# Loads and transposes in the order of need, and attention in groups of three query blocks with score tiles of 1536 columns

### Which function is being tuned?

```python
def reference(x, Wq, bq, Wk, bk, Wv, bv, Wo, bo, Wr, U, V, attr, Wa):   # x: (2, 8192, 2048)
    xn = _layernorm(x)
    # attention: b = 2, h = 16, dh = 128, t = 8192
    q = (xn @ Wq + bq).reshape(b, h, t, dh)        # note: no transpose, head h owns rows of q
    k = (xn @ Wk + bk).reshape(b, t, h, dh).transpose(0, 2, 3, 1)
    v = (xn @ Wv + bv).reshape(b, t, h, dh).transpose(0, 2, 1, 3)
    w = softmax(q @ k / sqrt(dh) + causal_mask)
    att = (w @ v).transpose(0, 2, 1, 3).reshape(b, t, h * dh) @ Wo + bo
    # routed block: top 2 of S = 32, rank 16
    sc = xn @ Wr.T
    g = softmax(sc) * top2_mask(sc); g = g / (g.sum(-1) + 1e-08)
    hU = einsum('bth,shr->btsr', xn, U)
    ffn = einsum('bts,btsr,srh->bth', g, hU, V) * (0.9 + 0.2 * (g @ sigmoid(attr @ Wa[0])))
    return x + att + ffn
```

### What was edited?

- GpSimd's loads of the start are put in another order, each behind a wait for an earlier one: x 0 to 3, Wk quarter 0 (once x 1 is there), Wk 1 (once x 3 is there), x 4 to 7 (once Wk 0 is there), Wk 2, Wk 3, the router weights, and Wv quarter by quarter.
- The transposes of the next chunk end two matmul groups before the unit ends (`ng - 2`).
- The small computation of the gate's weights moves from before the first transpose into the matmul groups 3 and 5.
- Attention has groups of three query blocks (or two), `ag`, with 12 units to a tile: 1536 score columns, two buffers of three PSUM banks. The accumulators of a group lie in one bank. A run of units with one key block is a single matmul as before, but is cut where a bank (4 units) ends. `out_tr` comes one tile earlier. On the core that starts at block 0 the groups alternate between the short and the long end.
- The attention result is stored block by block in DRAM (`ac_scr`), since groups of three no longer match the groups of four of the output projection.

```diff
--- before.py
+++ after.py
@@ -84,9 +84,10 @@
         for kind, c, first, m in units:
             ng = 4 * self.sub[c] if kind == "V" else 16
             self.grp0[kind, c] = len(self.groups)
             for i in range(ng):
-                self.groups.append((kind, c, i, range(first + i * m // ng,
-                                                      first + (i + 1) * m // ng)))
+                lo, hi = (min(m, x * m // (ng - 2)) for x in (i, i + 1))
+                self.groups.append((kind, c, i, range(first + lo, first + hi)))
         self.units = [(kind, c) for kind, c, *_ in units]
         self.npg = len(self.groups)
@@ -103,13 +104,25 @@
+        self.nag = -(-self.n // 3)
+        edges = [a + self.n * x // self.nag for x in range(self.nag + 1)]
+        self.ag = [(s, t - s) for s, t in zip(edges, edges[1:])]
+        if a == 0:
+            x = self.ag
+            self.ag = [x[i // 2] if i % 2 == 0 else x[-1 - i // 2] for i in range(len(x))]
+        self.lastag = [max(x for x, (s, nb) in enumerate(self.ag)
+                           if s < s4 + n4 and s4 < s + nb)
+                       for s4, n4 in self.og]
         self.tiles = []
-        for s, nb in self.og:
+        for s, nb in self.ag:
             us = [(k, q) for k in range(s) for q in range(nb)]
             us += [(s + t, q) for t in range(nb) for q in range(t, nb)]
             tiles = []
-            for x in range(0, len(us), 8):
-                part, pieces, tri = us[x:x + 8], [], []
+            for x in range(0, len(us), 12):
+                part, pieces, tri = us[x:x + 12], [], []
                 for y, (k, q) in enumerate(part):
                     if k == s + q:
                         tri.append(128 * y)
@@ -120,11 +133,11 @@
                         pieces.append((128 * y, k, q, 1))
                 tiles.append((128 * len(part), pieces, tri))
             self.tiles.append(tiles)
-        self.tl = [(h, G, i, len(self.tiles[G])) for h in range(H) for G in range(self.ng)
+        self.tl = [(h, G, i, len(self.tiles[G])) for h in range(H) for G in range(self.nag)
                    for i in range(len(self.tiles[G]))]
         self.ntl = len(self.tl)
         self.tph = sum(len(t) for t in self.tiles)
-        self.ngrp = H * self.ng
+        self.ngrp = H * self.nag
         self.lastt = [x for x, (h, G, i, ng) in enumerate(self.tl) if i == ng - 1]
         self.nmask = [0]
...
@@ -242,17 +255,22 @@
         rcp = [e(nc.sbuf_tensor(f"rcp{i}", [128, 4], F32)) for i in range(2)]
         rsm = e(nc.sbuf_tensor("rsm", [128, 8 * NOMAX], F32))
-        acc = [e(nc.psum_tensor(f"acc{i}", [128, 1024], F32)) for i in range(2)]
-        acc_bf = [a.bitcast(BF16) for a in acc]
-        pf = [acc[i // 2][:, (i % 2) * 512:(i % 2 + 1) * 512] for i in range(4)]
-        scp = [e(nc.psum_tensor(f"scp{i}", [128, 1024], F32)) for i in range(2)]
-        scp_bf = [a.bitcast(BF16) for a in scp]
-        spf = [scp[i // 2][:, (i % 2) * 512:(i % 2 + 1) * 512] for i in range(4)]
-        lgp = scp[1]
-        awp = scp[1][:, 512:1024]
+        ps = e(nc.psum_tensor("ps", [128, 4096], F32))
+        ps_bf = ps.bitcast(BF16)
+        pf = [ps[:, i * 512:(i + 1) * 512] for i in range(4)]
+        spf = [ps[:, (4 + i) * 512:(5 + i) * 512] for i in range(4)]
+        lgp = ps[:, 3072:4096]
+        awp = ps[:, 3584:4096]
+        gtp = ps_bf[0:S, 4096:8192]
+        def scp(n):
+            return ps[:, 1024 + n % 2 * 1536: 1024 + (n % 2 + 1) * 1536]
         def trp(b):
-            return scp_bf[0][:, 1024 * b: 1024 * b + 512]
+            return ps_bf[:, (4 + b) * 1024: (4 + b) * 1024 + 512]
         def sem(name):
             return e(nc.semaphore("s_" + name))
@@ -325,13 +343,13 @@
         NPT = 4
         def ptp(n):
-            return mem[:, R4 + (n % NPT) * 1024: R4 + (n % NPT + 1) * 1024]
+            return mem[:, R4 + (n % NPT) * 1536: R4 + (n % NPT + 1) * 1536]
         def obn(i):
-            return mem[:, R4 + 4096 + i * 512: R4 + 4096 + (i + 1) * 512]
+            return mem[:, R4 + 6144 + i * 384: R4 + 6144 + (i + 1) * 384]
         def obt(i):
-            return mem[:, R4 + 5120 + i * 512: R4 + 5120 + (i + 1) * 512]
+            return mem[:, R4 + 6912 + i * 384: R4 + 6912 + (i + 1) * 384]
         bo_b = memf[:, R4 // 2: R4 // 2 + D]
@@ -353,14 +371,15 @@
             assert R1 + NXR * 2 * D + 2 * JC * 512 <= head(P, 1)
         LAG = 3
-        TLAG = LAG + 2
+        TLAG = LAG + 1
         NRT = 18
         def o_acc(s, b):
-            return acc[s % 2][:, 256 * b: 256 * b + 129]
+            return ps[:, s % 2 * 512 + 129 * b: s % 2 * 512 + 129 * (b + 1)]
         def o_tr(s, b):
-            return acc_bf[s % 2][:, 512 * b + 264: 512 * b + 264 + 128]
+            return ps_bf[:, s % 2 * 1024 + 128 * b: s % 2 * 1024 + 128 * (b + 1)]
         s_pl = sem("place")
@@ -509,8 +528,9 @@
             head_load(1)
             def ac_load(G):
-                E.dma_start(out=group_cols(acg(G % 2), G, H),
-                            in_=group_cols(ac_scr[:, G * H * 512:(G + 1) * H * 512], G, H)
+                w = P.og[G][1] * H * 128
+                E.dma_start(out=acg(G % 2)[:, 0:w],
+                            in_=ac_scr[:, G * H * 512: G * H * 512 + w]
                             ).then_inc(s_acl[G % 2], 16)
                 E.dma_start(out=group_cols(gug(G % 2), G, JC),
                             in_=group_cols(gu_scr[:, G * JC * 512:(G + 1) * JC * 512], G, JC)
@@ -526,26 +546,29 @@
                 E.wait_ge(s_acs[(s - 1) % 2], 16 * ((s - 1) // 2 + 1))
             for s in range(P.ngrp):
-                h, G = s // P.ng, s % P.ng
-                w = P.og[G][1] * 128
-                if G == P.ng - 1 and h + 2 < H:
+                h, G = s // P.nag, s % P.nag
+                s0, nb = P.ag[G]
+                if G == P.nag - 1 and h + 2 < H:
                     E.wait_ge(s_pv, (h + 1) * P.tph)
                     head_load(h + 2)
+                for g in range(2):
+                    if h == H - 1 and G == P.lastag[g] + 1:
+                        ac_stored(s - 1)
+                        ac_load(g)
                 if s == P.ngrp - 1:
                     E.wait_ge(s_pv, P.ntl)
                     E.dma_start(out=bo_b, in_=bo_i).then_inc(s_bo, 16)
-                if h == H - 1 and 1 <= G <= 2:
-                    ac_stored(s - 1)
-                    ac_load(G - 1)
                 E.wait_ge(s_oev, s + 1)
-                E.dma_start(out=ac_scr[:, (G * H + h) * 512:(G * H + h) * 512 + w],
-                            in_=obt(s % 2)[:, 0:w]).then_inc(s_acs[s % 2], 16)
+                E.dma_start(out=ac_scr.rearrange("p (i h r) -> p i h r", h=H, r=128
+                                                 )[:, s0 - P.a: s0 - P.a + nb, h, :],
+                            in_=obt(s % 2)[:, 0: nb * 128].rearrange("p (i r) -> p i r", r=128)
+                            ).then_inc(s_acs[s % 2], 16)
                 if h == H - 1 and G == 0:
                     for i in range(NXR):
                         xr_load(i)
             ac_stored(P.ngrp - 1)
-            if P.ng == 2:
+            if P.lastag[1] == P.nag - 1:
                 ac_load(1)
             for i in range(P.n):
                 G = i // 4
@@ -575,16 +598,30 @@
                     xq[(t - P.b) * 128:(t - P.b + 1) * 128, :]
                 E.dma_start(out=xrow(t), in_=rows).then_inc(s_x[t % 4], 16)
             for t in range(4):
                 x_load(t)
-            for cb in range(NVC):
-                w_load(R0, cb, wk, s_w[cb])
+            E.wait_ge(s_x[1], 16)
+            w_load(R0, 0, wk, s_w[0])
+            E.wait_ge(s_x[3], 16)
+            w_load(R0, 1, wk, s_w[1])
+            E.wait_ge(s_w[0], 16)
             for t in range(4, 8):
                 x_load(t)
+            E.wait_ge(s_w[1], 16)
+            w_load(R0, 2, wk, s_w[2])
+            E.wait_ge(s_x[3], 32)
+            w_load(R0, 3, wk, s_w[3])
+            E.wait_ge(s_w[2], 16)
             E.dma_start(out=wrs.rearrange("p (dc s) -> p dc s", s=S),
                         in_=wr_i.rearrange("(dc p) s -> p dc s", p=128)).then_inc(s_wrs, 16)
-            for cb in range(NVC):
-                w_load(R1, cb, wv, s_wv[cb])
+            w_load(R1, 0, wv, s_wv[0])
+            E.wait_ge(s_w[3], 16)
+            w_load(R1, 1, wv, s_wv[1])
+            E.wait_ge(s_wv[0], 16)
+            w_load(R1, 2, wv, s_wv[2])
+            E.wait_ge(s_wv[1], 16)
+            w_load(R1, 3, wv, s_wv[3])
             first = P.b + P.sub[P.nkv]
             for t in range(8, first):
                 x_load(t)
@@ -596,6 +633,7 @@
             E.wait_ge(s_tr, 4 * P.nt)
             E.dma_start(out=us.rearrange("p (dc j) -> p dc j", j=J),
                         in_=u_fl.rearrange("(dc p) j -> p dc j", p=128)).then_inc(s_u, 16)
+            E.wait_ge(s_u, 16)
             for cb in range(NVC):
                 E.wait_ge(s_mm, P.grp0["Q", P.nc - 1] + 4 * (cb + 1))
```

(67 more changed lines are left out.)

### What did one profiled run look like?

One profiled execution on the slowest core, in us unless ns is written; L12 is line 12 of the kernel. 1 busy time (PEld: TensorE's weight loads), 2 busy tenths in 40 slices (PEclk: granted clock), 3 DMA queues, 4 the chain that ended last, 5 costly groups with the idle time before them and its releaser, 6 DMA issues.

```text
span 3259.5 us, 56204 instructions; the slowest of 8 cores (3123.4 to 3259.5 us)
## 1 busy us (share of the span) xinstructions
PE 3037.5 (93%) x21699; PEld 1693.8 (52%) x21699; DVE 845.1 (26%) x1929; ACT 1184.8 (36%) x1503; POOL 65.6 (2%) x85
## 2 busy tenths in 40 slices
PE   1799999999999999999999998999989999999997
PEld 0344444444554444454466666666666665444443
DVE  2203222223115333311222222222222222333332
ACT  0110100100201222221388888888888882000000
POOL 1000000000000000000000000000000000000000
PEclk9999999999999999999999999999999999999999
DMA  9922322231563332339511112111121132444432
GB/s 149 173 68 53 85 78 59 78 84 46 127 126 59 96 91 59 84 87 247 161 53 53 53 53 92 55 55 53 53 89 58 54 119 82 152 178 161 162 137 96
DMA packets 132479, 311.38 MB, mean 96 GB/s; under 512 B 10179, under 2 KB 104932, under 8 KB 120420
## 3 DMA queue, kind: packets, MB, share of 16 engines
q1 hardware_dynamic: 85588, 237.12, 20.5%
q0 software_dynamic: 46608, 70.39, 14.1%
HBM read 259.91 MB, written 117.96 MB: 116 GB/s over the span
## 4 chain that ended last, share of the span: by engine, by line
PE 71%; ACT 20%; issue 3%; DMA 3%; DVE 1%; another core or an unknown queue 1%; ACTq 0%; SPq 0%; DVEq 0%; POOLq 0%
PE acc L670 26%; ACT mem L1093 20%; PE acc L662 13%; PE scp L784 13%; PE scp L723 6%; PE acc L745 4%; PE scp L780 3%; PE acc L706 3%; PE scp L615 2%; DMA mem<-xb 1%; DMA ac_scr<-mem 0%; DMA ems<-e_mat 0%; DMA mem<-xo_scr 0%; PE scp L636 0%
## 5 line engine op out<-in xcount | busy, mean ns | idle before, releaser
L1093 ACT ACTIVATE mem<-scp 128x1024 bf16<-128x1024 f32 x1088 | 966.2, 946 | 138.4 <-PE scp L723 116.0
L670 PE MATMUL acc<-mem 128*128 128x512 bf16 (+1 forms) x4096 | 890.3, 374 | 18.4 <-DVE mem L835 11.0
L745 PE MATMUL acc<-mem 128*128 128x129 bf16 x7936 | 635.3, 221 | 41.3 <-DVE mem L980 38.4
L723 PE MATMUL scp<-mem 128*128 128x512 bf16 (+1 forms) x2640 | 609.7, 327 | 49.5 <-ACT mem L1093 47.7
L745 PEld LDWEIGHTS acc<-mem 128*128 128x128 bf16 x7936 | 529.6, 98 | 223.3 <-issue 52.6
L670 PEld LDWEIGHTS acc<-mem 128*128 128x128 bf16 x4096 | 394.3, 98 | 441.0 <-issue 28.3
L784 PE MATMUL scp<-mem 128*128 128x512 bf16 x1984 | 448.4, 379 | 0.0
L662 PE MATMUL acc<-mem 128*128 128x512 bf16 x1984 | 438.3, 379 | 0.0
L784 PEld LDWEIGHTS scp<-mem 128*128 128x128 bf16 x1984 | 194.2, 98 | 234.1
L662 PEld LDWEIGHTS acc<-mem 128*128 128x128 bf16 x1984 | 191.5, 98 | 219.8
L723 PEld LDWEIGHTS scp<-mem 128*128 128x128 bf16 x2640 | 190.3, 97 | 147.9 <-issue 86.3
(11 more groups left out here) (63 smaller groups left out, 802.8 us busy)
## 6 DMA issues: line engine op xcount, KB each, us to landing
mem<-xb SPq DMA_DIRECT2D x31, 1024.0 KB, 7.0
out<-mem SPq DMA_DIRECT2D x31, 1024.0 KB, 4.8
mem<-v_scr SPq DMA_DIRECT2D x16, 999.8 KB, 7.1
mem<-xb POOLq DMA_DIRECT2D x31, 512.0 KB, 7.3
mem<-xq POOLq DMA_DIRECT2D x31, 512.0 KB, 6.2
mem<-kt_scr SPq DMA_DIRECT2D x16, 992.0 KB, 5.0
mem<-qu_scr SPq DMA_DIRECT2D x16, 992.0 KB, 9.3
v_scr<-mem SPq DMA_DIRECT2D x28, 516.0 KB, 4.5
```

The source lines that it names most:

```text
L670: mm = E.matmul(pf[n % 4][:, 0: sub * 128], wblk(R0, i // 4)[:, dc * 512 + (i % 4) * 128: dc * 512 + (i % 4 + 1) * 128], xnt(b)[:, dc * CH ...
L723: mm = E.matmul(scp[n % 2][:, col: col + nb * 128], kth(P, b)[:, k * 128:(k + 1) * 128], qth(P, b)[:, q0: q0 + nb * 128], start=True, stop ...
L745: mm = E.matmul(o_acc(s, q), ptp(n)[:, c0: c0 + 128], vth(P, h % 2)[:, k * 129:(k + 1) * 129], start=(k == 0 and q % 2 == 0), stop=(k == s ...
L1093: E.activation(out=ptp(n)[:, 0:w], in_=scp[n % 2][:, 0:w], func=AF.Exp, bias=-C_SHIFT, scale=SCALE).then_inc(s_ex, 1)
```

### What were the times without the change?

| cores | query blocks each | span, us (cores 0 to 3 / 4 to 7) |
|---|---|---|
| 0 / 4 | 31 | 3259.5 / 3249.9 |
| 1 / 5 | 15 | 3148.9 / 3150.2 |
| 2 / 6 | 10 | 3123.4 / 3126.0 |
| 3 / 7 | 8 | 3235.5 / 3231.8 |

### Did it help?

Faster: a run takes 1.6% less time than it did.

| | median, us | range, us |
|---|---|---|
| before | 3261.59 | 3259.13 to 3619.38 |
| after | 3207.28 | 3205.38 to 3208.12 |

The ratio is 0.9839, with a 95% interval of 0.9823 to 0.9854: the change makes the kernel 1.6% faster. The forecast was 3145 us in a range of 3105 to 3190. The 3619.38 us is one execution in the chip's slower state, and comparisons here use fast executions alone. The slowest core is still one with 31 query blocks, not core 3.

The account below looks back on a forecast made before the run. Cores 0 (3259.5 us) and 3 (3235.5 us) were taken to set the end, with ScalarE saturated in core 3's attention. Core 3, becoming slowest, gave 3235 - 60 (start) - 30 (attention) = 3145 us, range 3105 to 3190.

Parts of the forecast that it names:

- both gains counted on: Two gains: chunk 1 beginning 60 us earlier on every core, and about 100 us returned in core 0's attention.
- The start, said to give 60 us: Start, every core: K of chunk 1 begins 50 to 70 us earlier, taken as 60, by loading Wk and x sooner.
- The rest of the term: Start: 12.6 MB loaded by about 82 us at 160 GB/s; K of chunk 0 ends near 98, or 100 to 120.
- Core 0's attention, said to give about 100 us: Core 0's attention: fewer tiles and alternation fill gaps at short groups, returning about 100 us; with the start, near 3100.
- Core 3, said to end at 3145 us: Core 3 becomes the slowest, at 3235 - 60 - 30 = 3145 us.
- Three terms: Core 3: 60 us from the start, 30 us (at most 35) from attention, nothing counted behind attention.
- the forecast's own sum: ScalarE in core 3's attention: 0.84 ns a column plus 164 ns fixed, about 110 showing; 1.40 us for a 12-unit tile.
- Which core ends last: Core 3 last at 3145 us, core 0 near 3100.
- The strongest way to the slower side: Chained loads: start gains nothing; narrower score matmuls: 1.6 us a tile, core 3 loses some 65 us; 3300 us; slower 0.03.

### Why was the prediction wrong: both gains counted on had a second thing in their way, each in VectorE's order?

The kernel went from 3261.6 to 3207.3 us, 1.6% faster, where 3145 us (3105 to 3190) were forecast. The main cause of what was gained is the attention of the cores with 31 query blocks, 49.3 us shorter on core 0 (1101.6 to 1052.3 us). It needs the alternation of short and long groups: with groups of three in order instead, the same attention takes 1140.9 us and the kernel 3294.9, slower than before the change. Whether the alternation alone, with the old groups of four, would have done as much was not run. Some 10 us more come from the transposes that end two matmul groups early: with them spread to the end again, attention on core 0 begins 9.3 us later and the kernel takes 3221.5 us. What was missing against the forecast is two waits of TensorE on VectorE on the slowest cores, 56.5 us in the start and 47.8 us in attention. With both lifted the kernel takes 3113.4 us, which is within the forecast range but 32 us below the figure forecast, because core 3 had been put too high.

**The start, said to give 60 us, gave 10.6 on core 0, and none of that from the order of loads.** The step that failed: the 24.6 us wait before K of chunk 1 was read as a wait for the last rows of chunk 1, so that loading these earlier would end it. The trace of before held the answer, in VectorE's row rather than TensorE's: "33.16 <-DMA mem<-xb" ahead of the statistics at 165.89 us. By the program, these are the statistics of row block 8, the first of chunk 2, whose load stands behind all of Wv in either order. After the change the same row reads 61.56 us and 165.94 us: work was done earlier and waited longer. With the old order put back alone the kernel took 3208.1 us, no different. With the one load of row block 8 moved behind the first quarter of Wv it took 3167.5 us, and attention on core 0 began 43 us earlier. The rest of the term held roughly: Wk and row blocks 0 to 7, forecast for 82 us, were there at 99.3 us, when the last quarter of Wk released the next load, and K of chunk 0 would have been through at about 118 us, within the 100 to 120 that the forecast allowed. The Trainium skill says in Perfetto Trace Analysis, section Tensor Engine Instruction, that VectorE and ScalarE are strictly first in, first out; the trace agrees, the copy at 167.14 us being of transposes that TensorE had issued by 111 us.

**Core 0's attention, said to give about 100 us, gave 49.** The step that failed: gaps near 10% of either engine were taken as gone with fewer tiles and alternation, without a look at what would end last at a group's end. TensorE's idle time there was 91.0 us before and 84.4 after. The wait for the copy of the transposed result shrank from 38.4 to 13.5 us, and the one for the exponentials from 47.7 to 17.9; a new one of 47.8 us, in 50 waits, came for the division. The division stands behind the masks of the tile three further on, the mask waits for its exponential, which is now of 1536 columns (1.45 us instead of 1.02), and the transposes come one tile earlier than before. With the division ahead of the masks, nothing else touched, this attention takes 1000.2 us and the kernel 3151.6; its gain over before is then 101.4 us, as much as had been forecast. Which of the two, the longer exponential or the earlier transposes, weighs more was not separated.

**Core 3, said to end at 3145 us, ended at 3134, from errors that cancelled: luck.** Three terms were off. Before attention it gained 16.1 us instead of 60: with row block 8 loaded early its attention begins at 2063.7 us, 55.9 before the old start, and with the transposes spread to the end again at 2122.5, so the 16 us are the transposes' alone.

In attention it gained 71.3 us instead of 30. Fewer and wider tiles did pay, but the time of a tile was mis-sized: 1.40 us on ScalarE and 1.39 on TensorE were estimated, and 656 tiles in 883.6 us are 1.347. On ScalarE the estimate divided five activations in 4.84 us by five; they are four intervals and one duration, so 0.955 us apart and not 0.97. The engine can go faster still: every other start in core 3's timeline of before (2400 to 2415 us) came 0.92 us after the one ahead, an overlap of about 100 ns, where the 0.97 leaves 53. With 0.92 in the forecast's own sum a tile of 1536 columns comes to about 1.35. The timeline suggests what held the others to 0.99: the scores of a tile begin about 0.15 us after the exponential two tiles before has ended, last 0.59, and the next exponential in that buffer begins about 0.16 later; with the 1.02 of the exponential this is 1.92 us for two tiles, against 1.91 measured. If so, ScalarE was not saturated, as the forecast had it, but in a round of waits over two buffers; no run tests this. After the change the starts are 1.345 us apart at a duration of 1.45, so some 105 ns overlap, and TensorE sets the pace: its tile takes 1.345 us too, and it waited 1.6 us for exponentials in the whole of attention. The Trainium skill, in ScalarE: Activation LUTs, section What ACT_TABLE_LOAD costs, has about 93 ns of overlap between back-to-back activations; these 100 and 105 ns are near it. A unit of the second product took TensorE 57.5 ns (0.69 us for 12) instead of the 60 taken.

Behind attention 13.9 us fell away that the sum had put at nothing. 12.1 of them are a wait of TensorE for the first load of the output projection. Before the change that load was issued behind the end of attention, at 3077.0 us; the change issues it ahead of the end, at 2974.9 us against 2987.1, and the wait is gone.

**Which core ends last was wrong as a result.** Core 3 was forecast last at 3145 us, 45 above core 0. Cores 0 and 4 stayed last, at 3203 and 3205 us. With both waits lifted core 0 (3108.5) is still above core 3 (3097.0).

**The strongest way to the slower side did not come.** Chained loads did not leave the DMA engines idle: they moved 156 GB/s on core 0 up to 170 us in both kernels. The narrower score matmuls did not make a tile take 1.6 us. The forecast priced that case at some 65 us; 656 tiles at 1.6 us are 1050 us, 95 more than the 954.9 of before. What could have made the kernel slower was not in the forecast: with groups of three in order, copies on core 0 wait 83.4 us for stores issued behind the loads of a new head, and the kernel is at 3294.9 us.

### What carries over to other kernels?

Follow a wait to the engine that everything else queues behind: when TensorE is released by VectorE, read what VectorE itself waited for, since an instruction that is only prefetch work for a later chunk can hold back one that is needed now. Loading in the order of need has to include every operand that an in-order engine touches on its way, not only those that the next matmul reads. When a tile gets longer, go through the group's end again: whatever waits for a later tile's result ahead of an urgent small operation is now waiting longer. When the pace of an engine is read off a stretch of n instructions that overlap, take the starts: the stretch holds n - 1 intervals and one duration, and uneven intervals hint that something else sets the pace.

### What did the runs show of the hardware that had not been expected?

- The share of TensorE's weight loads moved where its busy share hardly did. On core 3 the busy share in attention went from 98% to 99.7% (939.1 of 954.9 us, 881.3 of 883.6) while attention became 7.5% shorter; the weight loads went from 68% to 89% (651.7 and 788.6 us). The Trainium skill says in Perfetto Trace Analysis, section Identifying the Most-Contended Engine, that matmul busy time is a poor measure and weight load time a better one; these rows agree on the first. For the second they need care: the greater part of the rise is that there are 19% more weight loads (11,730 instead of 9,865), since 12 units now have 18 instead of 15.
- Score matmuls cut in more and narrower pieces cost TensorE almost nothing: six of 128 to 384 columns took 0.66 us for 1536 columns, where two of 512 took 0.43 us for 1024 (0.65 for 1536 at that rate).
- Stores of 256-byte pieces were not slower by themselves: a store of 96 KB took a median of 1.8 us from issue to landing in the changed kernel's attention on core 0, one of 128 KB 1.7 us before, though the packets under 512 bytes on the page of the slowest core went from 10,179 to 74,435. The 30 stores of 64 KB, which by the program stand next to the loads of a new head, took a median of 7.9 us.
- Behind a wait of 5.9 us TensorE resumed at the lower of its two clock levels. With the groups in order the granted clock was 1.00 from 1670 to 1678 us, 0.78 in the stretch with the wait (1678 to 1685) and 0.50 from 1685.0 to 1688.5, where 12 matmuls of the second product took 1.46 us instead of 0.85; from 1689 us it was 1.00 again. After the wait of 56.5 us in the start of the changed kernel it was 0.50 from 167 to 172 us.
